# Feed-forward second layer and four output projections as products of split operands, in a kernel of attention gated by a feed-forward

## The edit

W2 becomes, for each of its four blocks, three fp32r products. GpSimd splits the four relu outputs (HS) and the weights (W2S) for it. The outputs O of pairs 0 to 3 likewise: GpSimd splits the first four blocks of W_O (WOS), DVE splits the scaled results (OS). O of pairs 4 to 6 and of the last pair stay fp32. The splits of the third and fourth chunks of the projection weights, before a ScalarE copy and a DVE subtraction each, are now both on GpSimd (WH, WS). The high and low parts go to tiles that are in use for other things at other times, so that they wait for the last reader. All lists are set anew.

```diff
     "pe": [
-        "... K.0.0 Q.0 W1.1 B.0.0 B.0.1 W1.3 K.1.1 K.0.1 W1.0 V.0.2 B.0.2 B.0.3 K.2.0 W1.2",
-        "V.0.0 B.0.4 B.0.5 K.2.1 K.1.0 Q.1 Q.2 W2 B.1.0 S.0.0 S.0.1 B.1.1 V.0.5 V.0.6 B.1.2 S.0.2 S.0.3 S.0.4 B.1.3",
-        "K.3.0 V.0.7 V.0.4 B.1.4 S.0.5 B.1.5 K.3.1 Q.3 V.0.1 V.0.3 B.2.0 B.2.1 PV.0.0 PV.0.1 B.2.2 S.1.0 S.1.1 S.1.2",
-        "B.2.3 PV.0.2 PV.0.3 B.2.4 S.1.3 S.1.4 B.2.5 S.1.5 PV.0.4 PV.0.5 B.3.0 B.3.1 B.3.2 PV.1.0 PV.1.1 S.2.0 S.2.1",
-        "S.2.2 B.3.3 PV.1.2 PV.1.3 B.3.4 S.2.3 S.2.4 S.2.5 L.0 B.3.5 ...",
+        "... K.0.0 Q.0 W1.0 B.0.0 B.0.1 W1.3 W1.2 K.0.1 Q.1 B.0.2 W1.1 V.0.2 B.0.3 B.0.4",
+        "K.2.1 K.1.0 V.0.4 K.1.1 V.0.0 V.0.3 B.0.5 B.1.0 Q.2 K.2.0 W2 V.0.5 B.1.1 S.0.0 B.1.2 S.0.1 B.1.3 V.0.1 V.0.6",
+        "B.1.4 S.0.2 B.1.5 PV.0.0 S.0.3 B.2.0 S.0.4 S.0.5 B.2.1 K.3.1 K.3.0 Q.3 V.0.7 B.2.2 B.2.3 PV.0.1 PV.0.2",
+        "PV.0.3 B.2.4 S.1.0 S.1.1 S.1.2 B.2.5 PV.0.4 PV.0.5 S.1.3 B.3.0 S.1.4 S.1.5 L.0 B.3.1 ...",
...
-        "... L.5 L.6 S.7.3 S.7.4 S.7.5 PV.7.0 ... LL.0 LL.1 O.0 O.1 O.2 O.3 O.4 O.5 O.6 LO.0 LO.1",
+        "... L.6 S.7.3 S.7.4 S.7.5 PV.7.0 ... LL.0 LL.1 O.0 O.1 O.2 O.3 O.4 O.5 O.6 LO.0 LO.1",
     "dve": [
-        "... Q.2 Q.1 B.1.0 WS.2 B.1.1 ... M.2.0 WS.3 B.3.5 ...",
+        "... M.5.5 OS.0 B.7.2 ... M.7.0 OS.1 OS.2 M.7.1 OS.3 RR.5 M.7.2 M.7.3 M.7.4 RR.6 M.7.5 G",
     "pool": [
-        "NP.0 FH FL NP.1 W1S WS.0 WS.1 A.0.1 A.0.2 A.0.3 A.0.4 A.0.5 A.1.1 ...
+        "NP.0 FH NP.1 FL W1S WS.0 WS.1 HS.0 HS.3 HS.1 W2S HS.2 WOS A.0.1 WH.2 WS.2 WH.3 A.0.2 A.0.3 A.0.4 WS.3 A.0.5",
...
+                if e[0] == "HS":
+                    c = e[1]
+                    pool.wait_ge(*freed(("W1", c)))
+                    nc.gpsimd.tensor_copy(h_hi[c], h_sb[c]).then_inc(h_hi_done, 1)
+                    pool.wait_ge(h_hi_done, H_ORDER.index(c) + 1)
+                    nc.gpsimd.tensor_tensor(h_lo[c], h_sb[c], h_hi[c].bitcast(F32), ALU.subtract)\
+                        .then_inc(h_lo_done, 1)
+                if e[0] == "W2S":
...
+                    nc.gpsimd.tensor_copy(w1_hi[:, :], w2).then_inc(w2_hi_done, 1)
+                    pool.wait_ge(w2_hi_done, 1)
+                    nc.gpsimd.tensor_tensor(w1_lo[:, :], w2, w1_hi[:, :].bitcast(F32), ALU.subtract)\
+                        .then_inc(w2_lo_done, 1)
...
                 if e[0] == "W2":
-                    pe.wait_ge(ffn_in, 16)
-                    for c in range(FC):
-                        pe.wait_ge(*freed(("W1", c)))
+                    pe.wait_ge(w2_lo_done, 1)
                     claim(e)
                     out = bank_of(e)
-                    for c in range(FC):
-                        last = mm(out[:, :], w2_sb[:, c, :], h_sb[c], start=(c == 0), stop=(c == FC - 1))
+                    for n in range(FC):
+                        c = H_ORDER[n]
+                        cols = slice(c * P, (c + 1) * P)
+                        pe.wait_ge(h_lo_done, n + 1)
+                        mm(out[:, :], w1_hi[:, cols], h_hi[c], start=(n == 0), stop=False)
+                        mm(out[:, :], w1_hi[:, cols], h_lo[c], start=False, stop=False)
+                        last = mm(out[:, :], w1_lo[:, cols], h_hi[c], start=False, stop=(n == FC - 1))
...
-                    pe.wait_ge(z_done, p + 1)
-                    if p < LAST - 1:
+                    if p < SPLIT:
+                        pe.wait_ge(wo_lo_done, 1)
+                        pe.wait_ge(z_split, p + 1)
+                    else:
+                        pe.wait_ge(z_done, p + 1)
+                    if p < SPLIT:
+                        cols = slice(p * P, (p + 1) * P)
+                        mm(end[:, 0, :], w1_hi[:, cols], z_hi[p], start=(p == 0), stop=False)
+                        mm(end[:, 0, :], w1_hi[:, cols], z_lo[p], start=False, stop=False)
+                        last = mm(end[:, 0, :], w1_lo[:, cols], z_hi[p], start=False, stop=False)
+                    elif p < LAST - 1:
                         last = mm(end[:, 0, :], wo_sb[:, p, :], z[:, p, :], start=(p == 0), stop=(p == LAST - 2))
...
+                if e[0] == "OS":
...
+                    dve.wait_ge(z_done, p + 1)
+                    nc.vector.tensor_copy(z_hi[p], z[:, p, :]).then_inc(z_hi_done, 1)
+                    dve.wait_ge(z_hi_done, p + 1)
+                    nc.vector.tensor_tensor(z_lo[p], z[:, p, :], z_hi[p].bitcast(F32), ALU.subtract)\
+                        .then_inc(z_split, 1)
```

More of the change, by code:

```diff
@@ L46 @@
     "pe": [
[12 rows of a table removed]
[12 rows of a table added]
     ],
     "act": [
[7 rows of a table removed]
[7 rows of a table added]
     ],
     "dve": [
[9 rows of a table removed]
[9 rows of a table added]
     ],
     "pool": [
[3 rows of a table removed]
[4 rows of a table added]
     ],
     "sp": [
-        "RA.0 RB.0 RA.1 RC.0 RB.1 RA.2 RC.1 RA.3 RB.2 RB.3 RC.2 RA.4 RC.3 RB.4 RC.4 RA.5 RA.6 RB.5 RC.5 RB.6 RC.6",
+        "RA.0 RA.1 RB.0 RC.0 RB.1 RC.1 RA.2 RB.2 RC.2 RA.3 RA.4 RB.3 RB.4 RC.3 RA.5 RC.4 RB.5 RA.6 RB.6 RC.5 RC.6",
     ],
@@ L168, in attention_gated_by_ffn @@
         halves_before[e] = sum(entry[other] == entry[e] for other in work[:use[e]])
+    last_reader = {}
+    for e in work:
+        if e[0] in ("K", "Q", "V"):
+            for chunk in ((2 * e[1], 2 * e[1] + 1) if e[0] == "V" else (e[1] // 2,)):
+                last_reader[chunk] = e
+        if e[0] == "W1":
+            last_reader["w1"] = e
     first_of = {}
@@ L222, in attention_gated_by_ffn @@
         h_sb = [recip_wide[0], recip_wide[1], prob[:, RING - 1, 0, :], prob[:, RING - 1, 1, :]]
+        h_more = [sb(f"h_more{i}", [P, OWN], F32R) for i in (0, 1)]
+        flat = (lambda t: t[:, 2:4, :].rearrange("p r f -> p (r f)"))
+        h_hi = [flat(w_hi)[:, c * OWN:(c + 1) * OWN] for c in range(FC - 1)] + [h_more[0][:, :]]
+        h_lo = [flat(w_lo)[:, c * OWN:(c + 1) * OWN] for c in range(FC - 1)] + [h_more[1][:, :]]
         sums_wide = [sb(f"sums_wide{i}", [P, OWN // 2]) for i in (0, 1)]
@@ L240, in attention_gated_by_ffn @@
         turned = [sb(f"turned{i}", [P, 2, QT, BLOCK]) for i in (0, 1)]
+        SPLIT = 4
+        z_hi = [w_hi[:, :, :].rearrange("p r f -> p (r f)")[:, p * OWN:(p + 1) * OWN] for p in range(SPLIT)]
+        z_lo = [w_lo[:, :, :].rearrange("p r f -> p (r f)")[:, p * OWN:(p + 1) * OWN] for p in range(SPLIT)]
         recip_last = sb("recip_last", [P, OWN])
@@ L286, in attention_gated_by_ffn @@
         w1_hi_done = sem("w1_hi_done")
+        h_hi_done = sem("h_hi_done")
+        h_lo_done = sem("h_lo_done")
+        w2_hi_done = sem("w2_hi_done")
+        w2_lo_done = sem("w2_lo_done")
         w1_lo_done = sem("w1_lo_done")
@@ L309, in attention_gated_by_ffn @@
         z_done = sem("z_done")
+        z_hi_done = sem("z_hi_done")
+        z_split = sem("z_split")
+        wo_hi_done = sem("wo_hi_done")
+        wo_lo_done = sem("wo_lo_done")
         gate_chain = sem("gate_chain")
@@ L336, in sums_of, with reads @@
                      STEP * (j + 1) == part.stop) for i, part in enumerate(ENDS) if STEP * j < part.stop]
+        def reads(e, chunk):
+            if e[0] == "V":
+                return chunk in (2 * e[1], 2 * e[1] + 1)
+            if e[0] == "W1":
+                return chunk == "w1"
+            return e[0] in ("K", "Q") and e[1] // 2 == chunk
         def bank_of(e):
@@ L356, in freed @@
             return free_of(e), halves_before[e] + 1
+        H_ORDER = [e[1] for e in order("pool") if e[0] == "HS"]
         ffn_through = (proj_full, use[("W2",)] + 1)
@@ L452, in _ @@
                                             ALU.mult, ALU.add).then_inc(xn_pool, 1)
+                if e[0] == "HS":
[6 more added lines that the diff above has]
+                if e[0] == "W2S":
+                    for other in work:
+                        if reads(other, "w1") and other == last_reader["w1"]:
+                            pool.wait_ge(proj_full, use[other] + 1)
+                    pool.wait_ge(w1_lo_done, 1)
+                    pool.wait_ge(ffn_in, 16)
+                    w2 = w2_sb[:, :, :].rearrange("p c d -> p (c d)")
+                    nc.gpsimd.tensor_copy(w1_hi[:, :], w2).then_inc(w2_hi_done, 1)
+                    pool.wait_ge(w2_hi_done, 1)
+                    nc.gpsimd.tensor_tensor(w1_lo[:, :], w2, w1_hi[:, :].bitcast(F32), ALU.subtract)\
+                        .then_inc(w2_lo_done, 1)
+                if e[0] == "WOS":
+                    for other in work:
+                        if reads(other, "w1") and other == last_reader["w1"]:
+                            pool.wait_ge(proj_full, use[other] + 1)
+                    pool.wait_ge(w1_lo_done, 1)
+                    pool.wait_ge(*ffn_through)
+                    pool.wait_ge(late_in, 32)
+                    wo_first = wo_sb[:, 0:SPLIT, :].rearrange("p n d -> p (n d)")
+                    nc.gpsimd.tensor_copy(w1_hi[:, :], wo_first).then_inc(wo_hi_done, 1)
+                    pool.wait_ge(wo_hi_done, 1)
```

(16 more changed lines are left out.)

## The program it belongs to

```python
xn = _layernorm(x)                                   # x: (4, 1024, 128)
k, q, v = (einsum('ihd,bpd->biph', W, xn) for W in (W_K, W_Q, W_V))   # 16 heads of 64
attn = softmax(causal(einsum('biph,biqh->biqp', k, q)) / 8)
z = einsum('biph,biqp->biqh', v, attn)
s = einsum('df,bqf->bqd', W_O, z_flat)               # W_O: (128, 16 * 64)
h = relu(xn @ W1 + b1)                               # W1: (128, 512)
g = silu(h @ W2 + b2)                                # W2: (512, 128)
out = x + s * g
```

## The kernel as it stood

| | before |
|---|---|
| median of 3 runs | 151.26 us |
| the profiled execution's own time | 151.34 us |
| its span, from first to last instruction | 149.5 us |
| granted clock, cores 0 to 7 | 0.995 to 1.000 |
| PE busy | 143.3 us, 96% |
| DVE busy | 107.1 us, 72% |
| ACT busy | 98.9 us, 66% |
| POOL (GpSimd) busy | 89.1 us, 60% |
| chain that ended last | PE 92%, DVE 3%, DMA 2%, issue 1% |

### One profiled run, no edit

How to read it: one execution, slowest core, us unless ns; L and a number is a source line. 1 busy time by engine, 2 the same in 40 slices (tenths; PEclk the granted TensorE clock), 3 DMA queues, 4 the chain that set the end, 5 groups by cost and what they waited for, 6 DMA issues and landing times.

```text
span 149.5 us, 3190 instructions; the slowest of 8 cores (148.8 to 149.5 us)
## 1 busy us (share of the span) xinstructions
PE 143.3 (96%) x1146; PEld 99.2 (66%) x1146; DVE 107.1 (72%) x285; ACT 98.9 (66%) x187; POOL 89.1 (60%) x89
## 2 busy tenths in 40 slices
PE   6799999999999999999999999999999999999990
PEld 4566665587756866774777886676847865688450
DVE  1869897658996786899789668977465822059983
ACT  3287899988786786688659886679877786250000
POOL 7465100004919099699638469996599999895220
PEclk9999999999999999999999999999999999999998
DMA  4898000000000000000002000200004020002102
GB/s 132 227 305 262 31 7 0 2 0 0 0 4 0 0 4 0 1 0 5 2 2 71 4 0 1 71 4 0 4 7 126 15 75 0 0 8 71 70 2 70
DMA packets 5371, 5.93 MB, mean 40 GB/s; under 512 B 2412, under 2 KB 3436, under 8 KB 5356
## 3 DMA queue, kind: packets, MB, share of 16 engines
q1 hardware_dynamic: 5068, 5.47, 12.5%
q10 hardware_dynamic: 288, 0.26, 0.5%
HBM read 5.41 MB, written 0.29 MB: 38 GB/s over the span
## 4 chain that ended last, share of the span: by engine, by line
PE 92%; DVE 3%; DMA 2%; issue 1%; ACT 0%; DVEq 0%
PE pair L633 25%; PE z_ps L649 21%; PE pair L608 10%; PE pair L494 5%; PE pair L509 4%; PE pair L499 4%; PE pair L671 4%; PE pair L574 3%; PE pair L575 2%; PE pair L576 2%; PE pair L659 2%; PE pair L595 2%; DMA tokens<-x 2%; PE z_ps L515 1%; PE pair L649 1%; PE pair L538 1%
## 5 line engine op out<-in xcount | busy, mean ns | idle before, releaser
L472 POOL TENSOR_TENSOR acc<-acc,prob 128x768 f32<-128x768 f32 (+5 forms) x44 | 52.1, 1183 | 12.7 <-DVE prob L936 8.3
L788 ACT ACTIVATE prob<-pair 128x896 f32<-128x896 f32 (+4 forms) x48 | 37.0, 812 | 13.6 <-PE pair L633 13.0
L649 PE MATMUL z_ps<-prob,vals 128*64 128x384 f32 (+7 forms) x248 | 34.1, 408 | 0.0
L649 PEld LDWEIGHTS z_ps<-prob,vals 128*64 128x64 f32 x248 | 15.6, 136 | 13.2 <-issue 10.0
L911 DVE CUSTOM_DVE_ANT_0 pair<-pair,consts_sb,part_max 128x256 f32<-128x256 f32 (+1 forms) x32 | 18.5, 623 | 7.0 <-PE pair L608 6.6
L911 DVE CUSTOM_DVE_ANT_0 pair<-pair,consts_sb 128x256 f32<-128x256 f32 (+1 forms) x32 | 17.1, 583 | 8.1 <-PE pair L608 7.9
L936 DVE SCALAR_TENSOR_TENSOR prob<-prob,seen_ps 128x128 f32<-128x128 f32 (+1 forms) x56 | 14.8, 294 | 11.3 <-ACT prob L788 11.3
L918 DVE TENSOR_REDUCE part_max<-pair 128x2 f32<-128x1024 f32 x16 | 19.1, 1221 | 4.1 <-PE pair L608 4.0
L709 ACT ACTIVATE less_max<-turned 4x128 fp32r<-4x128 f32 x64 | 19.7, 307 | 3.4 <-DVE turned L980 2.5
L633 PE MATMUL pair<-q_hi,k_lo 64*128 64x448 f32 (+7 forms) x128 | 20.7, 311 | 0.0
L465 POOL COPY acc<-prob 128x128 f32<-128x128 f32 x8 | 2.3, 291 | 30.7 <-DVE prob L936 30.5
(11 more groups left out here) (102 smaller groups left out, 230.9 us busy)
## 6 DMA issues: line engine op xcount, KB each, us to landing
tokens<-recip_rows SPq DMA_DIRECT2D x14, 128.0 KB, 3.2
early<-wqkv SPq DMA_DIRECT2D x3, 384.0 KB, 9.4
wo_sb<-wo SPq DMA_DIRECT2D x1, 512.0 KB, 8.5
tokens<-x ACTq DMA_DIRECT2D x2, 128.0 KB, 3.4
tokens<-x SPq DMA_DIRECT2D x2, 128.0 KB, 3.2
early<-w SPq DMA_DIRECT2D x1, 256.0 KB, 4.3
early<-wqkv SPq DMA_DIRECT2D x1, 256.0 KB, 5.4
w_sb<-w SPq DMA_DIRECT2D x1, 256.0 KB, 8.3
```

The source lines that it names most:

```text
L472: nc.gpsimd.tensor_tensor(a[:, :, q0:OWN], a[:, :, q0:OWN], prob[:, slot % RING, :, col:col + queries_of(j)], ALU.add)\
L649: last = mm(bank[lo_half(h), to:to + q1 - q0], vals[:, HOME[p // 2], j, (p % 2) * P + h * DH:(p % 2) * P + (h + 1) * DH], prob[:, (p * NS ...
L788: nc.scalar.activation(prob[:, slot % RING, :, 0:width], pair_of(e)[:, :, 0:width], ACT.Exp)\
```

## Forecast, written ahead of the run

TensorE, busy for 96% of the span, was taken to bound the kernel. From 151.26 us, 1.3 us saved by the products and 0.3 us given back at the last scaling made 150.2 us, range 149.0 to 151.5 us.

## On the chip

Run time went up by 1.4%.

| | before | after |
|---|---|---|
| median | 151.25 us | 153.21 us |
| ratio to before, 95% interval | | 1.0135 [1.012, 1.015] |
| span of the profiled execution | 149.5 us | 151.4 us |

What follows compares the result with a forecast made beforehand.

Steps and rivals of the forecast that it cites:

- The products save 0.165 us for each of eight matmuls, 1.3 us.: TensorE, four matmuls in W2 and four in O: three fp32r products take 0.69 us against 0.855 us for one fp32 matmul.
- GpSimd's five splits ahead of W2 fit into its idle time.: GpSimd before its first addition, idle 20.1 us: W2 needs five of six added splits, 9.5 to 13 us.
- DVE's four splits of z lie late, where it is under half busy: DVE, late in the kernel: the four added splits of z fall where it is under half busy; no cost counted.
- Nothing is allowed for the new lists.: All engines' reordered lists: no cost counted, since TensorE's content in them is otherwise the same.
- The last scaling on GpSimd gives back 0.3 us.: Before O.6: outputs shorter by 0.66 us use up 0.34 us of slack behind the last scaling, losing about 0.3 us.
- The way to the other side, GpSimd's chain holding TensorE around 26 us and 50 us, 152.6 us: GpSimd's splits ahead of W2 and the earlier L.0 hold TensorE 2 to 3 us, giving about 152.6 us.

## Looking back

### Why the prediction was wrong

The forecast was 150.2 us, from 149.0 to 151.5 us (its terms add up to 150.26 us); the kernel took 153.21 us, 1.96 us more than the 151.25 us of before.

**The main cause** is DVE's splitting of the scaled results z for the outputs. With each split cut from 512 to 64 columns and everything else whole, the kernel took 151.40 us, 1.81 us less. On the eight cores (medians), the stretch from the first projection to the sums of the last pair falls by this from 129.41 us to 127.57 us, at two places on TensorE alone: 0.9 us at a scoring piece of the seventh pair, 1.0 us ahead of the last pair's sums. Without these splits the new lists (1.24 us) would have eaten the gain (1.17 us); with them the kernel is slower.

The account, with the changed kernel and the runs that take it apart (us, medians; the last two columns from the traces):

| kernel | time | first projection to last sums | outputs to end |
|---|---|---|---|
| before | 151.25 to 151.43 | 127.19 | 10.90 |
| new lists, nothing more split | 152.57 | 128.25 | 10.85 |
| and all split products, z split over 64 columns | 151.40 | 127.57 | 10.17 |
| the change | 153.21 | 129.41 | 10.23 |
| the change, splits of z in DVE's idle times | 153.80 | 128.87 | 11.29 |
| lists of before, W2 alone as split products | 152.64 | 127.20 | 10.84 |
| lists of before, all split products, splits of z in DVE's idle times | 153.74 | 127.91 | 12.23 |

The lists cost 1.24 us (with the third and fourth weight chunks' splits moved to GpSimd, which they contain), the products give back 1.17 us of it, and the splits of z cost 1.81 us.

Point by point:

- *The products save 0.165 us for each of eight matmuls, 1.3 us.* Right: W2 fell from 3.52 to 2.82 us, and the four outputs by 0.65 us.
- *GpSimd's five splits ahead of W2 fit into its idle time.* Right: they took 9.7 us, to 25.63 us, and W2 began at 26.15 us. That is 16.44 us behind the first projection (medians of the cores), against 16.49 us with the same lists and nothing split. The sums L.0, placed earlier, started at 52.25 us without a wait.
- *DVE's four splits of z lie late, where it is under half busy*, and so were given no cost. This is the step that failed first. In the kernel before, DVE's idle time was large enough in sum (from 120 to 134 us it was busy for 3.0 of 14 us; around the place of the first split, from 108 to 116 us, for 4.6 of 8 us), but its list is in order and GpSimd was not idle. A split that can take 1.1 us took 3.5 us beside GpSimd (the copy 1.57 us for 0.41 us, the subtraction 1.93 us for 0.69 us). It held a maximum that TensorE needed for its next scoring piece, by 0.5 us on the profiled core and 0.8 us as the median. Near the end two of them held a mask, for which GpSimd waited 0.81 us, and GpSimd's own additions grew from 2.10 to 2.59 us. Its sums of the last pair came 0.98 us late for TensorE. Putting the splits into DVE's idle times did not help (153.80 us). The maximum and the mask came early, and 0.54 us came back up to the last sums; but GpSimd's operations were still stretched, the wait before the last sums was 1.18 us on the slowest core, and the gate's reciprocal, now behind a split, slid by 2.5 us; from the outputs to the end it took 1.06 us more.
- *Nothing is allowed for the new lists.* This step failed as well: with nothing more split they took 1.24 us more than before, 1.06 us of it between the first projection and the last sums. The cost is spread over many entries, and which orders it comes from was not isolated. With the old order at the start alone the changed kernel took 152.90 us, but its interval overlaps, and with the new lists alone the first projection starts at 9.01 us for 8.97 us before, so a part of the start is not shown.
- *The last scaling on GpSimd gives back 0.3 us.* It did not: it was done at 142.98 us, and the output that needs it began at 145.26 us. That is partly because TensorE's work had become later; but with the narrow splits too, where it had not, the scaling was done at 142.27 us and the output began at 143.65 us.
- *The way to the other side, GpSimd's chain holding TensorE around 26 us and 50 us, 152.6 us:* near in its time by chance and wrong in its places. GpSimd did hold TensorE, but at 138 us.

W2's own saving depends on the lists. With the lists of before, W2 got shorter by 0.6 us and the scores behind it longer by 0.6 us, for they waited until ScalarE had emptied W2's bank; in the new lists, where other work stands between, the saving stays.

The Trainium skill, page "SBUF — State Buffer", sections "SBUF: two separate sides" and "Who interferes with whom", says that DVE and GpSimd arbitrate for one pair of ports, taken as a lock for the whole instruction, by DVE copies in the fast mode, by DVE operations with two SBUF inputs (these only against a GpSimd operation that reads SBUF), and by GpSimd; and that "Issue order, not op shape, decides who blocks." The traces agree, in both directions. With the narrow splits, a DVE subtraction of 64 columns that started 0.14 us behind GpSimd's addition of 2.10 us took 2.04 us and ended 0.08 us after it. In the changed kernel a subtraction of 512 columns that started 0.08 us ahead of the addition took its shortest, 0.69 us, and the addition took 2.59 us. The mask, which takes its second operand from PSUM, kept its 0.27 to 0.29 us beside busy GpSimd. How the 1.81 us divide between DVE's longer occupation and GpSimd's stretching was not isolated by a run. The 0.9 us at the scoring piece is DVE's lateness. Stretching alone, with neither the maximum nor the mask held, cost 0.71 us up to the last sums in the lists of before.

### What to carry to other kernels

An idle engine is not free time if what it is given shares its path to memory with a busy one: price a DVE copy or a two-operand subtraction in SBUF by its duration beside GpSimd (here a split, the two together, took three times its shortest), and price the other engine's loss too, above all where GpSimd carries the last sums. Time saved on the bounding engine must be followed to the next bank or semaphore it meets, since an evacuation that was just in time takes it all back (here W2's 0.6 us). A rearrangement of in-order lists is a change with a price of its own, to be measured without the rest of the change.

### What the hardware showed unasked

- A small DMA write lands late where a load of program code falls into it. A write of the reciprocals to DRAM landed after 1.4 us in the kernel before, and after 2.6 to 3.1 us on all eight cores of a kernel in which a 16 KB instruction packet of 1.13 us (on the slowest core) fell into it; there an output matmul waited 1.2 us for it. The same shows within one kernel. The second pair's write, in the changed kernel with the splits of z moved, landed after 1.40 to 1.42 us on the six cores where the packet had started 0.8 to 1.1 us ahead of it, and after 3.33 and 3.40 us on the two where it started 0.87 and 0.98 us behind. How the packet holds the write up is not shown. The page "Runtime: NRT & Kernel Launch" of the Trainium skill, section "Instruction fetch mechanics", says that the sequencer fetches its code in 16 KiB blocks over a DMA queue of its own, at a cost "mostly hidden". The trace agrees on the size of the packets; what it shows beyond this is a cost to another engine's transfer.
- TensorE pays for changes between kinds of matmul. In these traces a projection K takes 0.68 us from start to start behind another projection and 0.80 us behind a B; PV.1 takes 0.75 us between two PVs and 0.85 us ahead of a B. At these changes an order of entries costs or saves 0.1 us.
- Three fp32r products of 512 columns took 0.69 us, one fp32 product 0.855 us, all through.
